# Moving the last batch's projections, half of the recurrence's first input products, and the rows of the final stage, in a four-layer kernel

### What does this kernel compute?

```python
x = x + L0(x, cond)      # attention over 512 tokens, 16 heads of 16, key mask from cond
x = x + L1(x, cond)      # FiLM norm, qkv = xn @ W_qkv, q and k RMS-normed per head, softmax, o + o @ W_out
x = x + L2(cond, x)      # GRU over 256 time steps, state [8, 512]
x = x + L3(x, 1, cond)   # block sums -> keys -> softmax over 8 blocks -> one row per batch -> Wo -> layer norm

def cell(h, x):          # L2, for each of the 256 times
    gi = x @ W_ih + b_ih
    gh = h @ W_hh + b_hh
    i_r, i_z, i_n = jnp.split(gi, 3, axis=-1)
    h_r, h_z, h_n = jnp.split(gh, 3, axis=-1)
    r = jax.nn.sigmoid(i_r + h_r)
    z = jax.nn.sigmoid(i_z + h_z)
    n = jnp.tanh(i_n + r * h_n)
    h_new = (1.0 - z) * n + z * h
    return (h_new, h_new)
```

### What does the change do?

There are three parts. In the last batch the tokens' transposes and the q, k and v projections stand ahead of the residual of batch 6, which is done between the projections and the row maxima and their first half, into another pair of banks; q goes to device memory in two halves. The input products of the first 32 times are made in two halves of 16 times: the first half before the first step, the second half in the first 8 steps, where the matmuls that nobody reads stood; these 8 steps are written out instead of looped. In the last block one tile's transposes go ahead of a wait, the exponentials ahead of the copy of the projected sums, and another tile's transposes behind the first two rows that are added.

```diff
         def max1_banks(e):
-            return [pD[:, n, :] for n in range(2)] if e + 1 < B else spare_bank
+            return [pD[:, n, :] for n in range(2)] if e + 1 < B else spare_bank[2:] + [pC[:, n, :] for n in range(2)]
+        def hss_bank(e):
+            return pD[:, 0, 0:N] if e + 1 < B else pB[:, 1, 0:N]
+        def qk_banks(e):
+            return qk_bank if e + 1 < B else [pC[:, 0, :], pC[:, 1, :], pB[:, 0, :]]
+        def res_pair(e):
+            return pA if e == B - 2 else pD
...
+            if not with_max:
+                yield "tokens", 0
+                yield "xnT", 0
             yield "inv1", G - 2
...
-            yield "tokens", 0
-            yield "xnT", 0
-            for oc in range(DC):
-                yield "res", oc
+            if with_max:
+                yield "tokens", 0
+                yield "xnT", 0
+                for oc in range(DC):
+                    yield "res", oc
+                    yield from maxes(1)
+                yield "xT", 0
                 yield from maxes(1)
-            yield "xT", 0
-            yield from maxes(1)
...
         def lone_order():
-            for h in range(H):
+            for oc in range(DC - 1):
+                yield "res_last", oc
+            for h in range(4):
+                yield "max1", h
+            yield "res_last", DC - 1
+            for h in range(4, 8):
+                yield "max1", h
+            yield "xT_last", 0
+            for h in range(8, H):
                 yield "max1", h
...
                 pieces = ((0, range(0, DC), q1_rep, Q, ld_rep1), (1, range(0, DC // 2), k1_rep, K, ld_rep1), (1, range(DC // 2, DC), k1_rep, K, ld_rep1_end))
+                if e == B - 1:
+                    pieces = tuple((0, range(c, c + DC // 2), q1_rep, Q, ld_rep1) for c in (0, DC // 2)) + pieces[1:]
...
-        def blocks(eng, step, product):
-            with eng.Fori(0, BLOCKS - 1) as blk:
+        def blocks(eng, step, product, second):
+            for k in range(PLAIN // BODY):
+                for j in range(BODY):
+                    step(k * BODY + j, j, 0, False, k)
+                    second(k, j)
+            with eng.Fori(0, BLOCKS - 2) as blk:
+                rest_of_block(eng, step, product, blk)
                 with eng.Fori(0, PLAIN // BODY) as k:
                     for j in range(BODY):
-                        step(blk * TB + k * BODY + j, j, blk, True, k)
...
+                        step(blk * TB + k * BODY + (TB + j), j, blk + 1, True, k)
+            rest_of_block(eng, step, product, BLOCKS - 2)
...
+            def half_products(m, ks, half, bank):
+                for k in ks:
+                    if m == 0 and half == 0:
+                        pe.wait_ge(x_lo, k + 1)
+                    for w in range(2):
+                        for part in range(2):
+                            last = nc.tensor.matmul(bank[:, 0:B * TB // 2], w_in[w][:, k, m * P:m * P + P],
+                                                    x_first[:, half, part, k, :, :].rearrange("p b t -> p (b t)"),
+                                                    start=(k == 0 and w == 0 and part == 0), stop=(k == DC - 1 and w == 1 and part == 1))
+                if ks[-1] == DC - 1:
+                    last.then_inc(gi_ps, 1)
...
+            def second_products(k, j):
+                m = 3 * k
+                if j == 0:
+                    pe.wait_ge(x_lo, 2 * DC)
+                    pe.wait_ge(gi_out, MC + m)
+                    half_products(m, range(DC), 1, pG[0])
+                    half_products(m + 1, range(DC // 2), 1, pG[1])
+                else:
+                    half_products(m + 1, range(DC // 2, DC), 1, pG[1])
+                    pe.wait_ge(gi_out, MC + m + 1)
+                    half_products(m + 2, range(DC), 1, pG[0])
...
-            for m in range(RZ):
+            for m in range(MC):
+                if m == RZ - 1:
+                    pe.wait_ge(wko_ld, 32)
+                if RZ - 1 <= m < MC - 1:
+                    transpose(m - RZ + 1)
                 first_products(m)
...
             for m in range(MC):
-                evacuate(0, m, pG[m % 2], m >= RZ)
+                evacuate_half(m, 0, pG[m % 2])
+                if m == DC - 1:
+                    split_first(1)
...
+            transposed(5)
             pe.wait_ge(sm, 4)
             nc.tensor.transpose(turned, exps[:, :, :].rearrange("p s r -> p (s r)"), ident[:, :]).then_inc(wt_ps, 1)
             pe.wait_ge(wt_ok, 1)
+            nc.tensor.matmul(dens, weights[:, :], half[:, 0:1], start=True, stop=True).then_inc(pj_ps, 1)
             pe.wait_ge(rows_ok, 1)
-            nc.tensor.matmul(dens, weights[:, :], half[:, 0:1], start=True, stop=True)
             nc.tensor.matmul(projected, weights[:, :], block_proj[:, :], start=True, stop=True).then_inc(pj_ps, 1)
-            transposed(5)
             transposed(3)
-            pe.wait_ge(inv_ok, 1)
-            transposed(2)
...
             for i in range(AHEAD):
-                if i == 4:
+                if i in (2, 4):
                     transposed(i)
...
+            act.wait_ge(sm, 3)
+            nc.scalar.activation(exps[:, :, :], score[:, :, :].rearrange("p b n -> p (b n)").unsqueeze(1).broadcast_to([P, 2, R]), ACT.Exp).then_inc(sm, 1)
             act.wait_ge(rows_ps, 1)
             nc.scalar.activation(block_proj[:, :], rows, ACT.Copy).then_inc(rows_ok, 1)
-            act.wait_ge(sm, 3)
-            nc.scalar.activation(exps[:, :, :], score[:, :, :].rearrange("p b n -> p (b n)").unsqueeze(1).broadcast_to([P, 2, R]), ACT.Exp).then_inc(sm, 1)
```

More of the change, by code:

```diff
@@ L409, in rest_order @@
                 yield "row", 0
+            yield from (("v", n) for n in range(DC, DC * NC))
             if per_chunk == 0:
                 yield "w_ih_hi", 0
-            yield from (("v", n) for n in range(DC, DC * NC))
         def lone_order():
-            for h in range(H):
+            for oc in range(DC - 1):
[7 more added lines that the diff above has]
+            for h in range(8, H):
                 yield "max1", h
@@ L668, in qk_chunk @@
                         pe.wait_ge(v_ok, 2)
+                    elif e < B - 1:
+                        pe.wait_ge(xT_ok, e)
                     else:
-                        pe.wait_ge(xT_ok, e)
+                        pe.wait_ge(exp1_ok, e * H)
                 if m < M8:
@@ L674, in qk_chunk @@
                     for c in range(DC):
-                        last = nc.tensor.matmul(qk_bank[m % 3][:, 0:N], wqkv[:, c, m * P:m * P + P], xnT[:, c, :],
+                        last = nc.tensor.matmul(qk_banks(e)[m % 3][:, 0:N], wqkv[:, c, m * P:m * P + P], xnT[:, c, :],
                                                 start=(c == 0), stop=(c == DC - 1))
@@ L681, in qk_chunk @@
                         pe.wait_ge(hln_ok, e * M8 + (m - 1))
-                    nc.tensor.matmul(pD[:, 0, 0:N], head_ones[:, :], sq[(m - 1) % 2][:, :], start=True, stop=True).then_inc(hss_ps, 1)
+                    nc.tensor.matmul(hss_bank(e), head_ones[:, :], sq[(m - 1) % 2][:, :], start=True, stop=True).then_inc(hss_ps, 1)
             def v_tokens(e, n):
@@ L686, in v_tokens @@
                 if n == 0:
-                    pe.wait_ge(qn_ok, e * M8 + (M8 - 2))
+                    if e == B - 1:
+                        pe.wait_ge(oT_ok, e * G)
+                    else:
+                        pe.wait_ge(qn_ok, e * M8 + (M8 - 2))
                 elif n == DC:
@@ L697, in max1_scores @@
                 if h == 0:
-                    pe.wait_ge(ld_rep1, e * 128 + 128)
+                    pe.wait_ge(ld_rep1, e * 128 + (128 if e + 1 < B else 192))
                     if e + 1 < B:
@@ L701, in max1_scores @@
                     else:
-                        pe.wait_ge(exp1_ok, e * H)
+                        pe.wait_ge(qn_ok, e * M8 + M8)
+                        pe.wait_ge(hrs_ok, e * M8 + M8)
                     if e + 2 < B:
@@ L773, in out_of @@
                 def out_of(oc):
-                    return pD[:, oc // 2, (oc % 2) * N:(oc % 2) * N + N]
+                    return res_pair(e)[:, oc // 2, (oc % 2) * N:(oc % 2) * N + N]
                 def weights_part(oc, chunks):
@@ L831, in steps @@
                         residual(e, n)
+                    elif kind == "res_last":
+                        residual(e - 1, n)
             def film_chunk(m):
@@ L916, in head_rms @@
                     act.wait_ge(hss_ps, e * M8 + (m + 1))
+                    if e == B - 1 and m < 2:
+                        act.wait_ge(oT_ok, e * G - 1 + m)
                     if m >= 2:
                         act.wait_ge(qn_ok, e * M8 + (m - 1))
-                    nc.scalar.activation(head_rstd[m % 2][:, :], pD[:, 0, 0:N], ACT.Ln, bias=eps_h[:, 0:1]).then_inc(hln_ok, 1)
+                    nc.scalar.activation(head_rstd[m % 2][:, :], hss_bank(e), ACT.Ln, bias=eps_h[:, 0:1]).then_inc(hln_ok, 1)
                     act.wait_ge(hln_ok, e * M8 + (m + 1))
```

(98 more changed lines are left out.)

### What does the profiler show before the change?

One profiled execution on the slowest core, in us unless ns is written; L12 is line 12 of the kernel. 1 busy time (PEld: TensorE's weight loads), 2 busy tenths in 40 slices (PEclk: granted clock), 3 DMA queues, 4 the chain that ended last, 5 costly groups with the idle time before them and its releaser, 6 DMA issues. The chain is left out here.

```text
span 1930.9 us, 86900 instructions
## 1 busy us (share of the span) xinstructions
PE 1843.2 (95%) x33003; PEld 1399.2 (72%) x33003; DVE 1254.9 (65%) x5534; ACT 1083.8 (56%) x4096; POOL 373.3 (19%) x1388
## 2 busy tenths in 40 slices
PE   7977999999999999999979999999999999999997
PEld 3434465564746556464748999999999999999995
DVE  7446384756747475474354777777777777777776
ACT  0352736647374673747554665656565666666554
POOL 3000000000000000000001334343434343343335
PEclk7688999999999999999989999999999999999998
DMA  5221313223041322303242000000000000000002
GB/s 181 88 84 38 97 37 97 75 67 90 26 115 46 88 84 53 91 12 83 81 122 56 1 1 0 0 0 0 0 0 0 0 0 0 0 0 0 1 0 88
DMA packets 102331, 87.01 MB, mean 45 GB/s; under 512 B 14162, under 2 KB 89298, under 8 KB 102244
## 3 DMA queue, kind: packets, MB, share of 16 engines
q1 hardware_dynamic: 101220, 85.69, 15.6%
q0 software_dynamic: 384, 0.01, 0.0%
q10 hardware_dynamic: 640, 0.13, 0.0%
HBM read 60.46 MB, written 21.00 MB: 42 GB/s over the span
## 5 line engine op out<-in xcount | busy, mean ns | idle before, releaser
L1332 PE MATMUL bank_pair_A<-moving,rep 128*128 128x16 f16 x8192 | 317.6, 169 | 2.3 <-ACT bank_pair_C L1430 1.4
L1332 PE MATMUL bank_pair_B<-moving,rep 128*128 128x16 f16 x8192 | 315.6, 169 | 0.0
L1332 PE MATMUL bank_pair_C<-moving,rep 128*128 128x16 f16 x8192 | 315.5, 169 | 0.0
L1332 PEld LDWEIGHTS bank_pair_A<-moving,rep 128*128 128x128 f16 x8192 | 276.5, 96 | 12.5 <-issue 4.0
L1439 ACT ACTIVATE r_gate<-r_pre 128x16 f32<-128x16 f32 x512 | 110.8, 216 | 288.2 <-DVE r_pre L1519 288.2
L1332 PEld LDWEIGHTS bank_pair_B<-moving,rep 128*128 128x128 f16 x8192 | 259.2, 96 | 0.0
L1332 PEld LDWEIGHTS bank_pair_C<-moving,rep 128*128 128x128 f16 x8192 | 259.2, 96 | 0.0
L1319 PE MATMUL bank_pair_D<-x_part,w_in 128*128 128x256 f16 x1536 | 195.6, 272 | 3.4 <-DVE x_part L1491 2.6
L1519 DVE TENSOR_REDUCE r_pre<-bank_pair_A 128x16 f32<-128x32 f32 x512 | 98.0, 191 | 138.0 <-PE bank_pair_A L1332 138.0
L1215 POOL TENSOR_TENSOR x<-x,w_in 128x512 f32<-128x512 f32 x8 | 10.1, 1266 | 881.2 <-DMA w_in<-w_in 881.2
L1102 DVE TENSOR_REDUCE head_max<-bank_pair_A 128x2 f32<-128x1024 f32 x128 | 155.9, 1218 | 33.9 <-PE bank_pair_A L614 33.7
(11 more groups left out here) (306 smaller groups left out, 3744.3 us busy)
## 6 DMA issues: line engine op xcount, KB each, us to landing
rep<-parts SPq DMA_DIRECT2D x256, 64.0 KB
parts<-parts SPq DMA_DIRECT2D x44, 256.0 KB, 2.1
q_rep<-parts SPq DMA_DIRECT2D x32, 256.0 KB, 5.0
k_rep<-parts SPq DMA_DIRECT2D x64, 128.0 KB, 2.9
parts<-parts SPq DMA_DIRECT2D x40, 128.0 KB, 2.6
w_in<-in_x_dram SPq DMA_DIRECT2D x8, 512.0 KB, 3.8
x<-in_x_dram SPq DMA_DIRECT2D x8, 512.0 KB, 4.0
w_in<-w_in SPq DMA_DIRECT2D x128, 32.0 KB, 2.0
```

The source lines that it names most:

```text
L1332: last = nc.tensor.matmul(ps[part][:, o:o + 2 * B], w[:, k, (first + c) * P:(first + c) * P + P], moving[j % 2][:, k, :, :].rearrange("p s ...
```

### How fast was the old version?

| what | value |
|---|---|
| time, median of 3 runs | 1928.25 us (1926.4 to 1930.93) |
| the profiled execution: time, span | 1932.68 us, 1930.9 us |
| busy share of the span: TensorE, VectorE, ScalarE, GpSimd | 95%, 65%, 56%, 19% |
| first two layers | 0 to 1016 us |
| input products and transposes ahead of the recurrence | 1017.74 to 1043.2 us |
| start of the first six steps | 1044.77, 1048.45, 1052.71, 1056.14, 1059.41, 1062.69 us |
| granted TensorE clock, 975 to 985, 985 to 995 us | 0.66, 0.83 |
| granted TensorE clock, 1047 to 1050, 1050 to 1053, 1053 to 1056 us | 0.61, 0.50, 0.76 |
| granted TensorE clock, 1895 to 1899, 1899 to 1903, 1903 to 1907 us | 0.82, 0.50, 0.83 |
| DMA moved, 1020 to 1022, to 1024, to 1026, to 1028, to 1030 us | 176, 406, 386, 338, 16 GB/s |
| last block | 1891.3 us to the end |

### Faster or slower?

New time over old: 0.9953, so close to no change.

The changed kernel takes 1920.15 us (1917.72 to 1922.14, 5 runs) against 1928.83 us (1926.4 to 1931.26, 5 runs): the ratio is 0.9953, 95% interval 0.9939 to 0.9968, so about 9 us less. In a second comparison it took 1917.21 us against 1929.63 us, ratio 0.9944 (0.9928 to 0.9961).

What follows compares the result with a forecast made beforehand. The prediction held that all three parts act where one chain sets the time: 7 us from the last batch, net 2.5 from the halves and 2.5 from the last block, 12 us in sum, so 1916 us, 8 in 10 between 1908 and 1923.

Steps and rivals of the forecast that it cites:

- This mechanism: Last batch: the residual moved into TensorE's 5.85 us wait for k makes q and k ready 8.7 us earlier.
- The size, 7 us: Last batch: with VectorE then the limit, the row maxima end near 982 instead of 988.81, 7 us saved.
- 7 us saved ahead of the first step: Input products: half-width groups end near 1036 instead of 1043.2 us, 7 us saved.
- 3.5 us lost in the first 8 steps: First 8 steps: 24 half-width matmuls, about 1.3 us, replace eight of 0.87 us on full TensorE, 3.5 us lost.
- 1 us of waits: First 8 steps: about 1 us more lost for ScalarE's added evacuations and waits.
- the late biases and the late weights of the transposes: Ahead of the first step: biases land at 1020.83, so group 2 starts near 1021.8; transposes' weights land near 1028.
- The last block was forecast at 2.5 us: Last block: earlier exponentials and 2.01 us of low-clock transposes off the chain; VectorE then sets the pace; net 2.5 us.
- the exponentials ahead of ScalarE's copy: Last block: the exponentials no longer wait for the 0.6 us copy, a part of the 2.5 us gain.
- a way to a slower kernel: Recurrence: idle time ahead lowers the clock in 8 steps, 14 us; near 1933 us if other gains halve; chance slower 0.03.

### Why was the prediction right in its time and too high in its sum?

The forecast was 1916 us, in 1908 to 1923 us, by a gain of 12 us; measured were 1920.15 us and a gain of about 9 us (ratio 0.9953). The direction and the range held; three terms were too large or missing, and one was too small.

The main cause of the gain is the last batch. With this part alone the kernel took 1922.65 us against 1929.62 us. Before, TensorE waited 5.85 us for k from memory after the projections; now the 8.7 us residual of the batch before is done there, and the maxima end 6.5 us earlier, counted from the last common matmul. This mechanism was forecast as it happened. The size, 7 us, was too large, since it took for granted that everything behind the maxima would come as much earlier as they do: it is 6.5 us up to the maxima and 5.5 us up to the first input product. In between, TensorE's transposes and first scores ran at the lower clock: from the end of the maxima to the first weighing it took 7.53 us at a mean granted clock of 0.58, against 6.31 us at 0.73 before. Over all eight profiles this piece goes from 6.3 us at a clock of 0.73 to 7.7 us at 0.57. With the last block's part alone, so with the old order here, it took 7.65 us at 0.57; so that the new order causes the loss isn't shown. The forecast had no term for the clock in this stage.

The halves were forecast as 7 us saved ahead of the first step, 3.5 us lost in the first 8 steps and 1 us of waits, net 2.5 us. Ahead of the first step 5.8 to 6.7 us were saved; the late biases and the late weights of the transposes bounded it, as forecast, with waits of 1.02 and 2.59 us. The 3.5 us were right to the tenth at the upper clock: with the second halves taken out of the steps and the eight matmuls whose result nobody reads back in their place, the 8 steps took 26.43 us, and with them 29.96 us. A half-width matmul took 55 ns there (24 in 1.33 us). The Trainium skill, page "TensorE: Matmul & The Clock Gate", section "Wait — 56ns, not 53.3ns?", gives 55.6 ns from start to start for 128 columns at the upper level; the trace agrees. The 1 us for ScalarE's evacuations did not show at the upper clock; instead the clock fell in the first steps of some executions, and the same 8 steps took 32.0 us in the changed kernel's profile against 27.87 us before, where the clock fell as well. The term that was missing altogether is the loop: the forecast took the other 248 steps as unchanged, but with the loops arranged so that the first 8 steps could be written out these take 1.3 us more, 820.0 us in all five profiles with the new loops against 818.7 us in all three with the old. So the halves are worth 0.5 us in the changed kernel's profile and 0.8 to 4.6 us by the times of the halves alone. The profile of the halves alone gives 3.3 us, but there the clock fell before and not after: without that fall the old 8 steps would take about 26.2 us, an estimate from 3.28 us a step, and 1.6 us of the 3.3 go away.

The last block was forecast at 2.5 us; in the trace it is 3.5 us shorter. Part of the reason was wrong: the exponentials ahead of ScalarE's copy gained nothing. They started 0.44 us earlier with this part alone, but TensorE was then busy with the tile's transposes and began to transpose them 6.05 us after the block's first matmul, against 6.02 us before. What gained is that of the 24 tile transposes that stood in a row ahead of the first row, the first 8 of them taking 2.01 us at the lower clock, 16 left its way and the other 8 fit into the wait for `added`: the row is added 9.89 us after the block's first matmul instead of 13.54 us. The other gain is that the clock stayed at its upper level in all four profiles with the new last block, where it fell to 0.50 in all four with the old. In the kernel's time the gain isn't shown: with this part alone the ratio is 1.000 (0.9989 to 1.001), and with it taken out of the changed kernel the time rises by 1.1 us.

By the two profiles the sum is 5.5 us from the batch, 0.5 us from the halves and 3.5 us from the block, 9.5 us, where 7, 2.5 and 2.5 us were forecast. That the sum came so near owes something to luck: the block's larger term covers a part of the loop's missing one. The forecast also named a way to a slower kernel, that more idle time ahead of the recurrence holds the clock down for eight steps of 5 us each. It happened in part: the first two of the eight took 4.34 and 5.12 us. But the clock fell there in all three profiles of the old recurrence as well, which have no wait for the weights, and in only two of the five with the new, so the idle time as its cause isn't shown.

### What carries over to other kernels?

When an engine waits for a transfer that its own work started, look for work ahead of the start of that transfer which nobody needs yet, and put it into the wait: 8.7 us of such work, put into a wait of 5.85 us, gave 5.5 to 6 us. Work moved into steps whose engine has no gap is paid in full: each of the 8 steps got 0.46 us more of matmuls and took 0.47 us longer, so that of the 6.0 us saved ahead of them 3.5 us came back, and rebuilding the loop cost another 1.3 us in the steps that hadn't changed. Count stages from the last common instruction, since the same code before that point ended at 926.4 to 934.7 us in eight executions.

### What did the runs show of the hardware?

- The spread of executions of one kernel is as large as the gain: 1922.64 to 1932.97 us in 23 runs of the kernel before. Up to the point where nothing had changed, eight profiles already differ by 8.3 us.
- The fall of TensorE's clock at the start of the recurrence comes and goes in the same code: the first 8 steps took 29.96, 31.04 and 31.99 us in three executions with the same recurrence and the same last batch.
- A stretch of the same code right behind VectorE's reductions took 6.31 us at a mean granted clock of 0.73 and 7.65 us at 0.57.
- The two transfers of the biases, 6 KB each, took 3.3 and 3.6 us from issue to landing in the changed kernel and held ScalarE's first evacuation and with it TensorE's third group. The Trainium skill, page "DMA: Bandwidth & Descriptors", section "Anatomy of one DMA — SWDGE (gpsimd) path", puts the fixed cost of a transfer issued by GpSimd at about 2 us, mostly completion; these two were issued by SyncE and took longer, so the trace doesn't test that figure.
